# Layer 0 bond parts handed from chunk tiles to TensorE's tile, a lighter preparation, and table pieces shared five to three

**Trace summary.** One profiled execution on the slowest core, in us unless ns is written; L12 is line 12 of the kernel. 1 busy time (PEld: TensorE's weight loads), 2 busy tenths in 40 slices (PEclk: granted clock), 3 DMA queues, 4 the chain that ended last, 5 costly groups with the idle time before them and its releaser, 6 DMA issues. The chain is left out here.

```text
span 1864.6 us, 39779 instructions
## 1 busy us (share of the span) xinstructions
PE 1605.3 (86%) x11550; PEld 1302.4 (70%) x11551; DVE 1408.6 (76%) x1644; ACT 1092.1 (59%) x1609; POOL 625.9 (34%) x529
## 2 busy tenths in 40 slices
PE   4287778887999999999999689999999999999674
PEld 3144445555999999999999556666666666666564
DVE  4166667777999999999999367777777677776794
ACT  4011111224999999999999246666666566666561
POOL 0233333000000000000000188888888888886000
PEclk9999899998999999999999689999999999999655
DMA  8598998773000000000000144444444444442000
GB/s 236 145 214 205 210 209 207 157 154 66 1 0 0 0 0 0 0 0 0 0 0 0 41 95 92 103 93 93 93 92 99 85 103 93 93 98 63 1 0 10
DMA packets 191477, 146.76 MB, mean 79 GB/s; under 512 B 151177, under 2 KB 174009, under 8 KB 191442
## 3 DMA queue, kind: packets, MB, share of 16 engines
q1 hardware_dynamic: 103210, 97.22, 21.8%
q0 software_dynamic: 26928, 27.77, 7.6%
q10 hardware_dynamic: 61304, 21.35, 5.3%
HBM read 123.66 MB, written 22.09 MB: 78 GB/s over the span
## 5 line engine op out<-in xcount | busy, mean ns | idle before, releaser
L1116 PE MATMUL src_sums_ps<-src_place,src_masked 125*128 125x400 f32 x3200 | 581.9, 344 | 5.7 <-DVE src_place L1077 5.7
L1116 PEld LDWEIGHTS src_sums_ps<-src_place,src_masked 125*128 125x128 f32 x3200 | 581.6, 188 | 6.5 <-DVE src_masked L1070 6.4
L1360 POOL DMA_INDIRECT node_rows_m<-hidden_table,src_id_m x400 | 526.4, 1316 | 122.1 <-issue 114.8
L1381 DVE TENSOR_SCALAR pick_m<-index_m,consts_sb 128x1000 fp32r<-128x1000 int16 x550 | 428.0, 829 | 183.4 <-PE gather_ps_m L1512 171.2
L1512 PE MATMUL gather_ps_m<-pick_m,pair_parts 128*128 128x500 f32 x1300 | 389.2, 415 | 9.0 <-DVE pick_m L1381 9.0
L810 DVE SCALAR_TENSOR_TENSOR product_m<-near_m,consts_sb,spread_ps_m 128x1000 f32<-128x1000 uint8 x200 | 246.7, 1255 | 148.6 <-PE spread_ps_m L854 101.3
L1038 ACT ACTIVATE src_place<-node_iota,src_quarter_col 125x800 fp32r<-125x800 int16 x300 | 287.8, 960 | 52.2 <-PE src_sums_ps L1116 51.5
L1077 DVE TENSOR_SCALAR src_place<-node_iota,src_quarter_col 125x800 fp32r<-125x800 int16 x500 | 298.8, 631 | 10.0 <-PE src_sums_ps L1116 2.7
L1512 PEld LDWEIGHTS gather_ps_m<-pick_m,pair_parts 128*128 128x128 f32 x1300 | 223.9, 190 | 95.6 <-issue 45.4
L1044 ACT ACTIVATE src_place<-src_place 125x800 fp32r<-125x800 f32 x300 | 247.6, 857 | 0.0
L854 PE MATMUL spread_ps_m<-bonds_m,spread_close_sb 128*128 128x500 f32 x400 | 153.0, 467 | 103.7 <-DMA bonds_m<-bond_parts_dram 97.3
(11 more groups left out here) (139 smaller groups left out, 1373.6 us busy)
## 6 DMA issues: line engine op xcount, KB each, us to landing
table_rows_m<-edge_table ACTq DMA_DIRECT2D x400, 32.0 KB, 3.3
table_rows_m<-edge_table SPq DMA_DIRECT2D x400, 32.0 KB, 3.1
bonds_m<-bond_parts_dram SPq DMA_DIRECT2D x50, 250.0 KB, 3.7
near_m<-near_table SPq DMA_DIRECT2D x50, 250.0 KB, 3.9
index_m<-row_table SPq DMA_DIRECT2D x50, 250.0 KB
bond_m<-bond_parts_dram SPq DMA_DIRECT2D x100, 125.0 KB
bond_m<-bond_parts_dram SPq DMA_DIRECT2D x200, 62.5 KB
mask_m<-half_table SPq DMA_DIRECT2D x100, 125.0 KB, 3.1
```

The lines of the kernel that those rows point to most:

```text
L1116: last = nc.tensor.matmul(sums_ps[:, a, b, 0:HALF_QUARTER], masked[:, slot, t, 2 * a:2 * a + 2, :].rearrange("p q c -> p (q c)"), place[:, ...
L1360: pool.indirect_dma_start(node_rows[:, slot, t, :], None, hidden_table, bass.IndirectOffsetOnAxis(src_id[:, at:at + 1], 0)).then_inc(rows_ ...
L1381: nc.vector.tensor_scalar(pick[:, pick_slot(h), :], index[:, slot, :], node_id[:, h:h + 1], None, ALU.is_equal).then_inc(pick_ready, 1)
```

**Starting point.**

| | us |
|---|---|
| time, median of 3 runs | 1864.2 (1862.55 to 1867.42) |
| the profiled execution, its own time | 1866.22 |
| span of the profiled execution | 1864.6 |
| VectorE busy | 1408.6 |
| TensorE (PE) busy | 1605.3 |
| ScalarE (ACT) busy | 1092.1 |
| GpSimd (POOL) busy | 625.9 |

**Task.**

```python
# layer 0; pair_indices = [src, dst]
edge_mats = (bond_features @ kernel + bias).reshape(e, d, d)      # e=100000, d=32, bond 16
neighbors = atom_features[pair_indices[:, 1]]
transformed = jnp.einsum('eij,ej->ei', edge_mats, neighbors)
x = layernorm(x + segment_sum(transformed, pair_indices[:, 0]))
# layer 1
m = relu(concat([x[src], edge_attr_16]) @ W1.T + b1)
z = segment mean of m by dst
x = layernorm(x + relu(z @ W2.T + b2))
```

**Patch.**

- Preparation: the early split of eight supers' bonds is gone, with its loads and stores. The loads of node_iota and node_feats are issued after the stores, and waited for at the end of the message stage. The starts load is issued second.
- Message stage: the bond features come laid out by super (bond_supers, rows of 1000), so that a chunk of four supers is 64 rows. GpSimd loads a chunk, splits it into the high and low parts of a double-buffered chunk_parts, hands each super's 32 rows over by a DMA from chunk_parts to the super's slot of bonds (four slots, each with a semaphore), and then stores the parts to bond_parts_dram for layer 1. SyncE no longer loads bonds. VectorE sets bonds to one at the start, in place of two memsets on GpSimd. The weights of the spread are laid out for interleaved rows.
- SyncE issues five of a super's eight table pieces, ScalarE three.

```diff
                 sp.dma_start(rows_i[:, 0, :], by_prep(dst_rows)).then_inc(rows_loaded, 16)
+                sp.dma_start(starts[:, :], span_starts.partition_broadcast(PREP)).then_inc(rows_loaded, 16)
                 sp.dma_start(rows_i[:, 1, :], by_prep(src_rows)).then_inc(rows_loaded, 16)
-                sp.dma_start(starts[:, :], span_starts.partition_broadcast(PREP)).then_inc(rows_loaded, 16)
...
-                sp.wait_ge(early_split, 2)
-                sp.dma_start(by_segment(bond_parts_dram[0:BOND, 0:EARLY]), early_high[:, :].bitcast(F32)).then_inc(early_stored, 16)
-                sp.dma_start(by_segment(bond_parts_dram[BOND:, 0:EARLY]), early_low[:, :].bitcast(F32)).then_inc(early_stored, 16)
-                sp.dma_start(node_iota[:, :], node_row.partition_broadcast(EDGE_TILE)).then_inc(nodes_loaded, 16)
-                sp.dma_start(node_feats[:, :, :], x_nodes).then_inc(nodes_loaded, 16)
                 sp.wait_ge(halves_ready, 2)
                 for side in range(2):
                     for half in range(HALVES):
                         sp.dma_start(by_prep(half_table[side, half, :]), halves[:, side, half, :]).then_inc(rows_stored, 16)
-                sp.wait_ge(early_stored, 32)
                 sp.wait_ge(rows_stored, 16 * (3 + 2 * HALVES))
-                sp.wait_ge(nodes_loaded, 32)
+                sp.dma_start(node_iota[:, :], node_row.partition_broadcast(EDGE_TILE)).then_inc(nodes_loaded, 16)
+                sp.dma_start(node_feats[:, :, :], x_nodes).then_inc(nodes_loaded, 16)
...
-                pool.wait_ge(early_split, 1)
-                nc.gpsimd.tensor_tensor(early_low[:, :], early_whole[:, :], early_high[:, :], ALU.subtract).then_inc(early_split, 1)
...
-                act.dma_start(early_whole[:, :], by_segment(bond_rows[:, 0:EARLY])).then_inc(early_loaded, 16)
-                act.wait_ge(early_loaded, 16)
-                nc.scalar.activation(early_high[:, :], early_whole[:, :], ACT.Copy).then_inc(early_split, 1)
...
             paired_loop(sp, SUPERS, body)
             store_last_bonds(sp)
+            sp.wait_ge(nodes_loaded, 32)
...
+            dve.wait_ge(nodes_loaded, 32)
             make_pairs(step, nc.vector)
...
-        BOND_CHUNKS = (SUPERS - EARLY_SUPERS) // CHUNK_SUPERS
+        BOND_CHUNKS = SUPERS // CHUNK_SUPERS
+        CHUNK_ROWS = CHUNK_SUPERS * BOND
...
-        PAIR_SLOTS = TABLE_SLOTS // 2
-        bonds = sb(ctx, name("bonds"), [128, PAIR_SLOTS, 2, SUPER], F32R)
-        chunk_whole = sb(ctx, name("chunk_whole"), [128, CHUNK // BOND_SEGMENTS], F32)
-        chunk_high = sb(ctx, name("chunk_high"), [128, CHUNK // BOND_SEGMENTS], F32R)
-        chunk_low = sb(ctx, name("chunk_low"), [128, CHUNK // BOND_SEGMENTS], F32R)
+        bonds = sb(ctx, name("bonds"), [128, TABLE_SLOTS, SUPER], F32R)
+        chunk_whole = sb(ctx, name("chunk_whole"), [CHUNK_ROWS, SUPER], F32)
+        chunk_parts = sb(ctx, name("chunk_parts"), [CHUNK_ROWS, 2, SPLIT, SUPER], F32R)
...
-        SYNC_PIECES, SCALAR_PIECES = range(PIECES // 2), range(PIECES // 2, PIECES)
+        SYNC_SHARE = 5
+        SYNC_PIECES, SCALAR_PIECES = range(SYNC_SHARE), range(SYNC_SHARE, PIECES)
...
-                if not early(s, EARLY_SUPERS) and pair == 0:
-                    sp.wait_ge(chunk_stored, s * (32 // CHUNK_SUPERS) - 32 * (EARLY_SUPERS // CHUNK_SUPERS - 1))
-                    sp.sem_inc(slot_free, 1)
-                if first_use(s):
-                    sp.wait_ge(ones_set, 2)
                 if not early(s, TABLE_SLOTS):
                     sp.wait_ge(product_done, s * CLOSE_CHUNKS - (TABLE_SLOTS - 2) * CLOSE_CHUNKS)
                     sp.sem_inc(slot_free, 1)
-                sp.dma_start(bonds[0:SPLIT * BOND, pair, :, :].rearrange("b s e -> b (s e)").bitcast(F32), bond_parts_dram[:, bass.ds(start, 2 * SUPER)]).then_inc(bond_loaded[pair], 16)
                 sp.dma_start(near[:, pair * 2:pair * 2 + 2, :], near_table[0:1, bass.ds(start, 2 * SUPER)].partition_broadcast(128)
                              ).then_inc(index_loaded[pair], 16)
 
...
-            fourfold_loop(sp, body, first=EARLY_SUPERS // TABLE_SLOTS)
+            fourfold_loop(sp, body)
+            sp.wait_ge(nodes_loaded, 32)
 
         def vector_close(dve):
+            nc.vector.memset(bonds[:, :, :].bitcast(F32), 1.0).then_inc(ones_set, 1)
...
-            fourfold_loop(act, body, last=EARLY_SUPERS // TABLE_SLOTS)
...
-                                            bonds[:, slot // 2, slot % 2, k * GROUP:(k + 1) * GROUP], start=True, stop=True)
+                                            bonds[:, slot, k * GROUP:(k + 1) * GROUP], start=True, stop=True)
...
-                pe.wait_ge(bond_loaded[slot // 2], rounds(s, slot) * 16)
...
         def pool_close(pool):
-            nc.gpsimd.memset(bonds[:, :, :, :].bitcast(F32), 0.0).then_inc(ones_set, 1)
-            pool.wait_ge(ones_set, 1)
-            nc.gpsimd.memset(bonds[SPLIT * BOND:SPLIT * BOND + 1, :, :, :].bitcast(F32), 1.0).then_inc(ones_set, 1)
-
-            by_segment = lambda a: a.rearrange("b (s c) -> s b c", s=BOND_SEGMENTS)
-
             def load(i):
-                start = EARLY_SUPERS * SUPER + i * CHUNK
-                pool.dma_start(chunk_whole[:, :], by_segment(bond_rows[:, bass.ds(start, CHUNK)])).then_inc(chunk_loaded, 16)
-
-            def split(i, more):
-                start = EARLY_SUPERS * SUPER + i * CHUNK
+                pool.dma_start(chunk_whole[:, :], bond_supers[bass.ds(i * CHUNK_ROWS, CHUNK_ROWS), :]).then_inc(chunk_loaded, 16)
+
+            def split(i, half):
+                high, low = chunk_parts[:, half, 0, :], chunk_parts[:, half, 1, :]
                 pool.wait_ge(chunk_loaded, i * 16 + 16)
-                wait(pool, chunk_stored, i * 32)
+                if not early(i, 2):
+                    pool.wait_ge(chunk_stored, i * 16 * SPLIT - 16 * SPLIT)
+                    pool.sem_inc(chunk_free, 1)
+                nc.gpsimd.tensor_copy(high, chunk_whole[:, :]).then_inc(high_done, 1)
+                pool.wait_ge(high_done, i + 1)
                 pool.sem_inc(chunk_free, 1)
-                nc.gpsimd.tensor_copy(chunk_high[:, :], chunk_whole[:, :]).then_inc(high_done, 1)
-                pool.wait_ge(high_done, i + 1)
-                nc.gpsimd.tensor_tensor(chunk_low[:, :], chunk_whole[:, :], chunk_high[:, :], ALU.subtract).then_inc(low_done, 1)
+                nc.gpsimd.tensor_tensor(low, chunk_whole[:, :], high, ALU.subtract).then_inc(low_done, 1)
                 pool.wait_ge(low_done, i + 1)
-                pool.sem_inc(chunk_ready, 1)
+                pool.sem_inc(chunk_free, 1)
+
+            def hand_out(i, half):
+
+                for slot in range(CHUNK_SUPERS):
+                    rows = slice(slot * BOND, (slot + 1) * BOND)
+                    if not early(i, 1):
+                        pool.wait_ge(spread_done, (i * CHUNK_SUPERS + slot - TABLE_SLOTS + 1) * CLOSE_CHUNKS)
+                        pool.sem_inc(chunk_free, 1)
+                    elif slot == 0:
+                        pool.wait_ge(ones_set, 1)
+                    pool.dma_start(bonds[0:SPLIT * BOND, slot, :].bitcast(F32), chunk_parts[rows, half, :, :].bitcast(F32)).then_inc(bond_loaded[slot], 16)
+
+            def store(i, half):
+                for part in range(SPLIT):
+                    pool.dma_start(bond_parts_dram[part * BOND:(part + 1) * BOND, bass.ds(i * CHUNK, CHUNK)].rearrange("b (s e) -> s b e", e=SUPER),
+                                   chunk_parts[:, half, part, :].bitcast(F32)).then_inc(chunk_stored, 16)
+
+            def body(i, half, more=True):
+                split(i, half)
                 if more:
                     load(i + 1)
-                for part, of in ((bond_parts_dram[0:BOND, :], chunk_high), (bond_parts_dram[BOND:, :], chunk_low)):
-                    pool.dma_start(by_segment(part[:, bass.ds(start, CHUNK)]), of[:, :].bitcast(F32)).then_inc(chunk_stored, 16)
+                hand_out(i, half)
+                store(i, half)
 
             load(0)
-            pool.wait_ge(ones_set, 2)
-            split(0, True)
-            with pool.Fori(1, BOND_CHUNKS - 1) as i:
-                split(i, True)
-            split(BOND_CHUNKS - 1, False)
-            pool.wait_ge(chunk_stored, 32 * BOND_CHUNKS)
+            body(0, 0)
+            body(1, 1)
+            with pool.Fori(1, BOND_CHUNKS // 2) as r:
+                body(r * 2, 0)
+                body(r * 2 + 1, 1)
+            body(BOND_CHUNKS - 1, 0, more=False)
+            pool.wait_ge(chunk_stored, 16 * SPLIT * BOND_CHUNKS)
 
         far_sync, far_vector, far_scalar, far_tensor, far_pool = far
 
@@ -1777,12 +1770,12 @@
               a["L0_gnn_bias"].reshape(D, D).T, a["L1_gnn_W2"].T, np.tile(a["L1_gnn_b2"][None, :], (128, 1)), sum_quarters, sum_parts, np.eye(128),
               close_row // (BOND + 1), node_col, a["L1_gnn_b1"][:, None]]
     consts = np.concatenate([full(block) for block in consts], axis=1)
```

(23 more changed lines are left out.)

**After the run.** The kernel now needs 7.4% more time.

The changed kernel takes 2000.84 us (median of 4 runs, 1996.26 to 2010.79) against 1864.93 us before (median of 4, 1862.55 to 1867.42): ratio 1.0736, interval 1.0691 to 1.0781. That is 136 us slower, where 39 us less had been forecast. The span of the profiled execution is 1994.7 us.

What follows compares the result with a forecast made beforehand. With the bond wait gone, DMA was to bind layer 0's close loop at 3.1 to 3.3 us a super, SyncE close at 3.15. Loop minus 30 and start minus 9 gave 1864 - 30 - 9 = 1825 us, range 1795 to 1852.

Steps and rivals of the forecast that it cites:

- a super needs 3.1 us of full DMA time: Layer 0's close loop: 2.33 us without GpSimd plus a quarter of a 3.1 us chunk; 3.3 us at share 0.93.
- the sum of a pair: SyncE's queue in the loop: ten issues, near load and register loads take about 6.3 us per two supers, binding at 3.15.
- the bond wait: Layer 0's close loop: TensorE's wait for bond loads, 43.4 us over 280 us, should go as GpSimd hands slots over earlier.
- The slower side that the forecast named: Loop: hand-overs queue late behind GpSimd's stores and SyncE's longer share binds; 3.75 us a super, about 1872 us; slower 0.06.
- its other half: Loop, within the strongest way to slower: SyncE's longer share binds; with late hand-overs, a super takes 3.75 us.
- the DMA limit: Layer 0's close loop: DMA binds once the bond wait goes, at 3.1 us a super, or 3.3 at share 0.93.
- the 332 expected: Layer 0's close loop: its 362 us (81 to 443) become about 332, minus 30.
- the start: Before the loop's first product: minus 14 for the preparation and plus 5 for the first chunk.
- Minus 14 for the preparation: Preparation, ended at 69.9: early bond split goes and node loads are no longer waited for, minus 14 us.
- plus 5 for the first chunk: Before the first spread: chunk loaded, split over double the columns and handed over, while GpSimd's two memsets leave; plus 5 us.
- minus 9: Ahead of the loop: the forecast's term for preparation and first chunk together, 9 us less.
- the 39 expected: Whole kernel: forecast gain, from minus 30 in the loop and minus 9 ahead of it, 1864 to 1825 us.

**Why the prediction was wrong.**

The loss has two causes of like size, both in how the transfers are issued and laid out, and neither in the hand-over.

**Main cause, the stores on few DMA engines.** The change stores a chunk's bond parts with four supers as the outermost dimension, and each store then lies on a few of the 16 DMA engines. For 5 us a chunk only 8.2 packets are in flight, against 14.7 before, and the table pieces wait: SyncE's ten issues take 10.55 us in place of 5.96, and TensorE waits 6.6 us for pieces once a chunk, 92.8 us from 100 to 380 us, against 5.5 before. Storing the same bytes with 16 rows outermost took the time from 2000.8 to 1937.8 us, and with the share at four and four from 1948.3 to 1851.4: 63 and 97 us. Cut into as many stores of the same size, but with two supers outermost, it stayed at 2002.5. The forecast reasoned that the bytes stay the same, and so that a super needs 3.1 us of full DMA time, or 3.3 us at a share of 0.93. This step failed: it counted bytes over 16 engines and never asked over how many of them each transfer lies. A super took 5.0 us at a share of 0.71. The Trainium skill, DMA: Bandwidth & Descriptors, "Why a DMA increments its semaphore by 16 and not by 1", would have said it: the number of engines follows the outermost dimension, by which the store has 4 here, 8 before the change and 16 when it is cut by super. The store's semaphore, with 12 of 32 increments late, agrees for the 4.

**Second cause, SyncE's queue.** The forecast said that SyncE, with five of eight pieces, would need about 6.3 us a pair of supers and bind at 3.15 us a super, below the DMA engines. In the kernel after, a pair that no store disturbs takes 7.99 us, and the kernel before with the share alone changed takes 1947.7 us against 1866.7: 81 us. In the changed kernel with the store cut by super the share costs 86 us (1937.8 against 1851.4), and with the store as it was 53 (2000.8 against 1948.3). The step that failed is the sum of a pair. Ten pieces at the 4.54 us of eight are 5.7 us, and with the near load only some 0.3 us are left of the 6.3 for the loading of registers. But in the kernel before 0.7 us in front of the eight pieces and 0.5 to 0.9 behind them pass in which no DMA is issued, and a pair takes 6.56 to 6.94 us. In the 7.99 us after the change ten pieces take 5.96, the near load 0.46 and the time without issues 1.6. Beside GpSimd's transfers the pieces take longer still: with the share alone changed a pair takes 9.7 us on average from 100 to 300 us, and 8.07 to 8.41 once GpSimd is done. It was also overlooked that SyncE paced the kernel before: it waited 1.1 us in all from 100 to 380 us, and its pair of 6.56 to 6.94 us is the loop's 3.33 us a super once GpSimd was done. TensorE's wait for bonds, 43.4 us, was a wait for SyncE to come round to issuing them: it grew to 58.1 us when SyncE got two more pieces a pair and nothing else changed.

The two overlap in part. Put back alone into the changed kernel that has neither (1851.4 us), the store's shape costs 97 us and the share 86, but both together 149. The rest of the change is worth minus 15.

**Right, the bond wait.** TensorE's wait for bond parts is gone after the first super: GpSimd's hand-overs wait for slots, 161.9 us from 100 to 380 us. The slower side that the forecast named had the hand-overs late, which never happened; its other half, that SyncE's longer share binds, was right, but given as 3.75 us a super for 5.0 measured. In the 5.0 the stores have a share that this side did not name.

**Near, the DMA limit.** With the store cut by super and the share at four and four a super takes 3.4 us at a share of 0.94 to 0.97, where 3.3 us at 0.93 had been worked out. That is about 3.3 us of full DMA time and not 3.1. The loop then takes 345 us and not the 332 expected.

**Right, the start.** Minus 14 for the preparation measured as minus 15, plus 5 for the first chunk as plus 7 (20.8 us from the start of the stage to the first product, against 13.5): together minus 7.7 for minus 9.

Without the two faults, the hand-over and the lighter preparation bring 15.3 us (1851.4 against 1866.7, ratio 0.9921, interval 0.9902 to 0.994), less than the 39 expected. The two profiled executions lie further apart, 20.5 us: 12 in the loop and 9 ahead of it.

**What to carry to other kernels.**

Before moving DMA issues from one queue to another, measure the period of the queue that issues, from one iteration's first issue to the next, with all gaps; a queue that waits for nothing may be what paces the loop, even where another engine's wait carries the name of a tile it loads. Then see whether its issues are stretched: here eight pieces took 4.54 us when undisturbed and up to 6.9 when the DMA engines were full. When a transfer is laid out anew, look at the outermost dimension on both sides as well as at the bytes: here 16 outermost took 1937.8 us and 2 outermost 2002.5, since such stores hold up the transfers of other queues too. A DMA share that fell while the loop slowed (0.93 to 0.71, and 0.93 to 0.76) stood here for one of these two causes, not for bandwidth.

**What the runs showed of the hardware.**

- The same 500 KB a chunk, in four stores of 125 KB, cost 65 us more over 25 chunks (2002.5 against 1937.8 us) with an outermost dimension of 2 than with one of 16. The delay also reaches the queues of SyncE and ScalarE while they issue: 10.55 us for ten pieces against 5.96, and 4.88 us for three against 1.4 at best.
- A table piece of 32 KB costs SyncE 0.57 to 0.6 us of issue when undisturbed (4.54 us for eight, 5.96 for ten). Beside GpSimd's transfers it costs more: 6.3 to 7.3 us for ten from 311 to 338 us with the store cut by super, and 6.2 to 8.4 us for ten from 205 to 280 us in the kernel before with five and three, which falls to 5.8 to 6.0 from 329 to 369 us, once GpSimd is done. What in those transfers does it was not tried.
- TensorE's clock followed the holes. The granted clock was 0.50, the lower level of 1.2 GHz, from 314 to 322 us in the kernel after, around a stretch in which TensorE did nothing, from 311.5 to 318.1 us, and 0.79 from 200 to 300 us. In the hole's wake the pair of spreads takes 1.20 us in place of 0.72. With both faults put right the clock was 1.00 from 200 to 300 us. The lower clock didn't make the time: SyncE's queue, which waits for nothing, paces the kernel after.
